# A fused two-layer hybrid network: Down products in two banks, one value projection moved, and the scan stage reordered

**Trace summary.** How to read it: one execution, slowest core, us unless ns; L and a number is a source line. 1 busy time by engine, 2 the same in 40 slices (tenths; PEclk the granted TensorE clock), 3 DMA queues, 4 the chain that set the end, 5 groups by cost and what they waited for, 6 DMA issues and landing times.

```text
span 1105.1 us, 16075 instructions
## 1 busy us (share of the span) xinstructions
PE 1039.6 (94%) x6100; PEld 419.5 (38%) x6100; DVE 740.2 (67%) x1196; ACT 683.6 (62%) x1144; POOL 169.8 (15%) x119
## 2 busy tenths in 40 slices
PE   9799999988999999999999999999999979999998
PEld 5233333335433333333333334443334323334443
DVE  2688327346999999999999721034899997971110
ACT  4787525346088888888888774357676855724331
POOL 0222631006000001000000000000333341440000
PEclk9999999999999999999999999999999999999999
DMA  8000000038870321303000000000000000000000
GB/s 274 1 1 1 0 1 0 0 125 239 264 135 3 66 43 26 64 4 65 8 4 7 9 1 1 0 1 0 1 0 1 1 0 1 1 10 1 9 10 9
DMA packets 30243, 38.37 MB, mean 35 GB/s; under 512 B 7004, under 2 KB 21340, under 8 KB 29784
## 3 DMA queue, kind: packets, MB, share of 16 engines
q1 hardware_dynamic: 30168, 37.36, 13.1%
HBM read 23.23 MB, written 13.86 MB: 34 GB/s over the span
## 4 chain that ended last, share of the span: by engine, by line
PE 60%; DVE 13%; ACT 7%; issue 2%; DVEq 0%; ACTq 0%
PE PS L1536 17%; PE PS L1059 10%; PE PS L1035 6%; DVE ffn L947 6%; ACT arena L1069 3%; PE PS L1521 2%; PE PS L1524 2%; PE PS L937 2%; PE PS L1547 2%; DVE PS L1084 2%; PE PS L1603 2%; PE PS L1101 1%; ACT arena L1075 1%; PE PS L1713 1%; PE PS L1002 1%
## 5 line engine op out<-in xcount | busy, mean ns | idle before, releaser
L1069 ACT ACTIVATE arena<-PS 128x384 f32<-128x384 f32 (+1 forms) x512 | 257.9, 547 | 81.5 <-PE PS L1035 68.9
L947 DVE CUSTOM_DVE_ANT_0 ffn<-PS,XP 128x1024 bf16<-128x1024 f32 x256 | 301.3, 1217 | 6.7 <-PE PS L937 5.0
L937 PE MATMUL PS<-arena 48*128 48x512 bf16 (+3 forms) x704 | 172.3, 323 | 5.6 <-DVE MX L947 5.5
L1035 PE MATMUL PS<-arena 50*128 50x512 bf16 (+3 forms) x640 | 169.2, 317 | 1.7 <-ACT arena L1069 1.7
L1059 PE MATMUL PS<-arena 128*32 128x256 f32 x2048 | 162.1, 392 | 1.4 <-ACT arena L1080 0.5
L1566 ACT ACTIVATE arena<-PS,w_scl 128x512 f32<-128x512 f32 x64 | 43.6, 687 | 125.8 <-PE PS L1536 125.6
L1536 PE MATMUL PS<-arena,w_h1T 128*128 128x512 f32 x256 | 115.4, 594 | 0.3 <-DVE arena L1575 0.3
L1536 PE MATMUL PS<-arena,w_h2T 128*128 128x512 f32 x256 | 115.0, 594 | 0.0
L1035 PEld LDWEIGHTS PS<-arena 50*128 50x128 bf16 x640 | 49.4, 93 | 101.6 <-ACT arena L1069 65.9
L1750 DVE TENSOR_TENSOR_SCAN arena<-arena 128x512 f32<-128x512 f32 x64 | 81.6, 1275 | 2.7 <-ACT arena L1734 2.5
L1536 PEld LDWEIGHTS PS<-arena,w_h1T 128*128 128x128 f32 x256 | 48.3, 190 | 59.4 <-issue 54.0
(11 more groups left out here) (233 smaller groups left out, 1575.7 us busy)
## 6 DMA issues: line engine op xcount, KB each, us to landing
arena<-scr SPq DMA_DIRECT2D x64, 192.0 KB, 5.4
scr<-arena SPq DMA_DIRECT2D x16, 384.0 KB, 4.6
scr<-arena SPq DMA_DIRECT2D x16, 256.0 KB, 4.2
scr<-arena SPq DMA_DIRECT2D x16, 128.0 KB, 3.0
XP<-xT SPq DMA_DIRECT2D x1, 1024.0 KB, 4.9
w_h1T<-h1T SPq DMA_DIRECT2D x1, 1024.0 KB, 7.2
w_h2T<-h2T SPq DMA_DIRECT2D x1, 1024.0 KB, 8.4
out_xT<-XR SPq DMA_DIRECT2D x4, 256.0 KB, 2.2
```

The costliest lines, as they stand in the source:

```text
L937: mm = t.matmul(PS[:, bank, k0 - lo:k1 - lo], packed(m, g, v, slice(q * P, (q + 1) * P), KP), packed(m, g, 2 + v, slice(k0, k1), KP), star ...
L947: v.tensor_tensor_reduce(JUNK[:, u % 2, :], PS[:, bank:bank + 2, :].rearrange("p a b -> p (a b)"), STRIP[:, at:at + S], 1.0, -3.0e38, ALU. ...
L1035: mm = t.matmul(PS[:, score_bank(T, i), at:at + b_ - a_], packed(n, g, 2 + v, slice(kt * P, (kt + 1) * P), KP + MROWS), packed(n, g, v, sl ...
L1069: nc.scalar.activation(PT[:, T % 2, score_head(T, i), a0_:a1_], PS[:, score_bank(T, i), a0_:a1_], ACT.Exp).then_inc(s_free, 1)
```

**Timings so far.**

| | before |
|---|---|
| time, median of 3 runs | 1106.72 us |
| the profiled execution's own time | 1106.86 us |
| its span | 1105.1 us |
| TensorE (PE) busy | 1039.6 us, 94% |
| VectorE (DVE) busy | 740.2 us, 67% |
| ScalarE (ACT) busy | 683.6 us, 62% |
| GpSimd (POOL) busy | 169.8 us, 15% |
| granted TensorE clock, mean | 0.995 |
| chain that ended last | PE 60%, DVE 13%, ACT 7% of the span |

**Task.**

```python
x = x + dilated_window_attention(ln(x))   # 16 heads, window +-16 in steps of 2
x = x + ffn0(ln(x))                       # silu(x Wg) * (x Wu), then Wd; hidden 384
x = x + gated_scan(ln(x))
x = x + ffn0(ln(x))
x = x + decayed_full_attention(ln(x))     # 16 heads, low-rank k and v
x = x + ffn1(ln(x))                       # silu(x W1) * (x W2), gelu(h H1), gelu(h H2), W3; hidden 512
x = x + state_space_scan(ln(x))           # 128 channels x 16 states, conv, group norm, gates
x = x + ffn1(ln(x))
```

```python
h = exp(dt * A) * h + dt * B * x
y = sum(h * C, states);  s = mean(h * sigmoid(sg), channels)
```

**Modification.** In the layer-0 FFN the second chunk's Down products go into bank 4 and the first's into bank 5, and both wait for the same count of residuals. In the first attention the second part of the next chunk's value projection (the fifth block) stands behind the values of the window before, and three unread products stand in its place in the first chunk. In the scan schedule: LN7 of chunk 3 swaps banks 0 and 1, with the wait for its affine result moved one tick later and a wait for its logarithm ahead of the first up product; the passes of steps 32 and 47 go ahead of the step's products, and those of 11 and 20 directly behind them; the state products go behind such passes; GpSimd's first addition of step 31 waits for the drive of step 32; the eviction of z and the decays of chunk 2 stand one step earlier.

```diff
@@ -417,10 +417,12 @@
                         a0_project_pe(t, c - 1, (0, 1))
                     if c > 0 and w == 4:
                         a0_project_pe(t, c - 1, (2, 3))
-                    if c + 1 < NCH and w == 4:
-                        a0_v_pe(t, c + 1, 1)
+                    if c == 0 and w == 4:
+                        unread_pe(t, 3, 6)
                 if n > 0:
                     a0_values_pe(t, n - 1)
+                if c + 1 < NCH and w == 4:
+                    a0_v_pe(t, c + 1, 1)
             a0_project_pe(t, NCH - 1, (0, 1, 2, 3))
 
         def a0_square_act(a, c):
@@ -585,9 +587,9 @@
                 if j == 0:
                     t.wait_ge(ln_free, ln_count(k, NCH - 1))
                 stage = (1, 3)[use]
-                t.wait_ge(x_ready, 1 + NCH * stage + c)
+                t.wait_ge(x_ready, 1 + NCH * stage + (c - j))
                 for b in range(NJ0):
-                    mm = t.matmul(PS[:, 4, :], ffn0[:, 2 * HID0 + b * P:2 * HID0 + (b + 1) * P], F0_H[:, j, b, :],
+                    mm = t.matmul(PS[:, 5 - j, :], ffn0[:, 2 * HID0 + b * P:2 * HID0 + (b + 1) * P], F0_H[:, j, b, :],
                                   start=(b == 0), stop=(b == NJ0 - 1))
                 mm.then_inc(f0_y, 1)
             with t.Fori(0, NCH // 2) as i:
@@ -621,9 +623,9 @@
                 if natural:
 
                     dst = XR[:, bass.ds((c - j) * CH, S)].rearrange("p (a two) -> p a two", two=2)[:, :, j]
-                    v.tensor_tensor(dst, PS[:, 4, :], XP[:, chunk(c)], ALU.add).then_inc(x_ready, 1)
+                    v.tensor_tensor(dst, PS[:, 5 - j, :], XP[:, chunk(c)], ALU.add).then_inc(x_ready, 1)
                 else:
-                    v.tensor_tensor(XR[:, chunk(c)], PS[:, 4, :], XR[:, chunk(c)], ALU.add).then_inc(x_ready, 1)
+                    v.tensor_tensor(XR[:, chunk(c)], PS[:, 5 - j, :], XR[:, chunk(c)], ALU.add).then_inc(x_ready, 1)
             with v.Fori(0, NCH // 2) as i:
                 up(i * 2, 0)
                 up(i * 2 + 1, 1)
@@ -1514,12 +1516,14 @@
                 if k < 4:
                     if k == 0:
                         t.wait_ge(ln_free, 1 + (late_count(LN5[c // 2], c % 2) if i < NCH else chunk_count(LN8[c])))
-                        if i == 4:
-                            t.wait_ge(ln_free, 1 + chunk_count(LN7[3]))
                     x = XN[:, chunk(c)]
+                    if g == 4 * F1_TICKS + 1:
+                        t.wait_ge(ln_free, 1 + chunk_count(LN7[3]))
                     ring_free(t, i, 2 * k)
                     t.matmul(PS[:, ring_bank(i, 2 * k), :], w1T[:, k * P:(k + 1) * P], x, start=True,
                              stop=True).then_inc(f1_gate, 1)
+                    if g == 4 * F1_TICKS:
+                        t.wait_ge(ln_log, chunk_root(LN7[3]))
                     ring_free(t, i, 2 * k + 1)
                     t.matmul(PS[:, ring_bank(i, 2 * k + 1), :], w2T[:, k * P:(k + 1) * P], x, start=True,
                              stop=True).then_inc(f1_gu, 1)
@@ -1718,8 +1722,6 @@
             if u + 1 < NU:
                 inputs_pe(t, u + 1)
             outputs_pe(t, u)
-            if u % 4 == 0 and u > 0:
-                states_pe(t, u // 4 - 1)
 
         def decay_act(a, u0):
 
@@ -1809,6 +1811,8 @@
         def step_pool(g, u):
 
             behind_scan(g, u)
+            if u == 2 * DS - 1:
+                g.wait_ge(m_dbx, u + 2)
             if u % 4 == 3:
                 pair_pool(g, u // 4, 0)
             elif u % 4 == 0 and u >= 4:
@@ -1917,7 +1921,7 @@
             return ticks_by(u) - (0 if u in IDLE_STEPS else 2 if u in DOUBLE_STEPS else 1), ticks_by(u)
 
         TAIL = ticks_by(NU - 1)
-        TICKS_LEAD = (7, 25, 36, 50)
+        TICKS_FIRST, TICKS_LEAD = (32, 47), (7, 11, 20, 25, 36, 50)
         assert ticks_by(19) == 3 * F1_TICKS and ticks_by(37) == 4 * F1_TICKS
         LN5_TICK = 16
 
@@ -1945,9 +1949,13 @@
             inputs_pe(t, 0)
 
             for u in range(NU):
+                if u in TICKS_FIRST:
+                    f1_pe(t, *ticks(u))
                 step_pe(t, u)
                 if u in TICKS_LEAD:
                     f1_pe(t, *ticks(u))
+                if u % 4 == 0 and u > 0:
+                    states_pe(t, u // 4 - 1)
                 if u == 1:
                     t.wait_ge(x_f1, 2)
                     chunk_center_pe(t, 1, 3, XR)
@@ -1996,11 +2004,11 @@
                     chunk_center_pe(t, 0, 3, XR)
                 if u == 41:
                     t.wait_ge(ln_free, 1 + chunk_count(LN6[3]))
-                    chunk_center_pe(t, 3, 0, XN)
+                    chunk_center_pe(t, 3, 1, XN)
                     t.wait_ge(x_m, 2)
                     chunk_var_pe(t, LN8[0], 0, 6)
                 if u == 42:
-                    chunk_var_pe(t, LN7[3], 3, 1)
+                    chunk_var_pe(t, LN7[3], 3, 0)
                 if u == 44:
                     m_project_pe(t, 3, 0, 2)
                 if u == 45:
@@ -2012,7 +2020,7 @@
                     chunk_center_pe(t, 1, 3, XR)
                 if u == 50:
                     chunk_var_pe(t, LN8[1], 1, 6)
-                if u not in TICKS_LEAD:
+                if u not in TICKS_FIRST and u not in TICKS_LEAD:
                     f1_pe(t, *ticks(u))
                 if u == 3 * DS - 1:
                     f1_pe(t, ticks_by(u), ticks_by(u) + PAUSE)
@@ -2107,7 +2115,6 @@
                 if u == 29:
                     m_x_silu_act(a, 2)
                     m_softplus_act(a, 2)
-                if u == 30:
                     m_evict_z_act(a, 2)
                     decay_act(a, 32)
                 if u == 32:
@@ -2121,10 +2128,10 @@
                 if u == 40:
                     chunk_square_act(a, LN8[0], 0, 3)
                 if u == 41:
-                    chunk_square_act(a, LN7[3], 3, 0)
+                    chunk_square_act(a, LN7[3], 3, 1)
                     chunk_root_act(a, LN8[0], 0, 6)
                 if u == 42:
-                    chunk_root_act(a, LN7[3], 3, 1)
+                    chunk_root_act(a, LN7[3], 3, 0)
                 if u == 44:
                     m_evict_xdt_act(a, 3)
                     m_z_silu_act(a, 2)
@@ -2207,7 +2214,7 @@
                 if u == 42:
                     chunk_scale_dve(v, LN8[0], 0, 3, XN)
                 if u == 43:
-                    chunk_affine_dve(v, LN7[3], 3, 0)
+                    chunk_affine_dve(v, LN7[3], 3, 1)
                 if u == 45:
                     m_conv_dve(v, 3)
                 if u == 46:
```

**Estimate beforehand.** TensorE, busy for 1039.6 of 1105.1 us, was taken as the bound, so only its waits could be won. The terms summed to 10.5 us plus some tenths, giving 1096 us, range 1091.5 to 1101.

**Effect.** The edit saved 1.4% of the run time.

| | before | after |
|---|---|---|
| median | 1106.58 us (4 runs, 1104.39 to 1108.14) | 1091.31 us (4 runs, 1089.96 to 1093.07) |
| ratio to before | | 0.9859, 95% interval 0.9843 to 0.9875 |
| span of the profiled execution | 1105.1 us | 1088.2 us |
| granted TensorE clock, mean | 0.995 | 0.999 |

What follows compares the result with a forecast made beforehand.

Steps and rivals of the forecast that it cites:

- Layer-0 FFN, minus 4.0 us: Layer-0 FFN: a second bank removes four 1.0 us waits of Down products for VectorE, and nothing else; minus 4.0 us.
- 1 us of idle and 1 us of slowed products: First attention, before the fifth block's value projection: values issued first cut TensorE's idle time and slowed products; minus 2.0 us.
- At most 4.9 us at the pause; VectorE must keep up, so I count 3.5 us: Scan, chunk 3's norm: first gate and up pair runs before the affine norm ends; at most 4.9 us, counted 3.5.
- Pass 47, 1 us; later state products, additions and decays, zero to 1 us: Scan: pass 47 ahead of its step covers 1.65 us of waiting, counted 1 us; the other reorderings zero to 1 us.
- The rival: Scan: VectorE becomes the limit, and reordered passes and decays delay TensorE beyond the first gains; about 1109 us, slower 0.03.

**Why the time fell by more than forecast.**

**The main cause** is that TensorE, busy for 94% of the span, no longer stands at its waits in the layer-0 FFN, at the pause of the scan (steps 43 and 44) and at step 47, nor for as long at step 32, and that little of this is taken back behind. With the norm of chunk 3 in swapped banks alone (so that a first gate and up pair runs ahead of that norm's end) the kernel took 1101.1 us against 1106.6; with two banks for the Down products alone 1102.4; with the scan's order alone 1103.0; with the first attention's move alone 1106.1. The four differences add up to 13.7 us, and the whole change measures 15.3, equal within the intervals (each single ratio is uncertain by 0.11 to 0.17%, some 1.2 to 1.9 us).

**The clock's share.** Executions at the same granted clock can be compared: at 0.997 the kernel before took 1103.93 to 1104.42 us (eight executions) and the changed one 1092.53 and 1093.07. That is 11.5 us; the other 3.8 us of the 15.3 are half clock that the changed kernel has less of. Between the two profiled executions the half clock is worth 5.9 us of the 16.9, an estimate from the leads: 1.1 at the start, 1.6 in the first attention, 1.6 at 656 us and 1.6 at the pause. Only the last is tied to the change by a run.

**"Layer-0 FFN, minus 4.0 us"**: right in mechanism, too small. The four waits of 1.0 us are gone. From the first Down product to the next Up product it took 6.39 us and now 5.15, 1.24 us each time, since a restart also loses the overlap with the product before. Between the traces, with this part alone as in the whole, that is 4.9 us.

**"1 us of idle and 1 us of slowed products" in the first attention, minus 2.0 us**: the number came out, 2.1 us between the traces and 2.2 with that part alone, but by luck. With only the Down products changed, and the attention's wait of 2.25 us still there, the same stretch gained 1.6 us, since no half clock followed. The move itself is worth 0.6 us: 0.3 in the first chunk, where 1.56 us of unread products fill most of the wait, and 0.3 in the later ones. Both traces with the move have a new wait of 0.8 and 1.2 us for a load in the second attention, which none of the six traces without it has and which takes this back; that the move causes it is not shown. In the time that part alone gives 0.5 us (2.0 faster to 0.7 slower).

**"At most 4.9 us at the pause; VectorE must keep up, so I count 3.5 us"**: this discount was a wrong step. With the swap of banks alone the traces part by 4.94 us there, the full bound. Before, VectorE had itself stood idle for 2.6 us behind the pause, waiting for the pass that TensorE held back, so it came forward with it. Of the 4.9 us, 1.6 was the half clock behind the wait: with unread products in the wait, the two products of the pass ran at full clock and that much was gained, though the wait's end stayed where it was. The kernel before showed it (two records of the pass in 2.04 us, where a pair takes 1.02 at full clock).

**"Pass 47, 1 us; later state products, additions and decays, zero to 1 us"**: the largest error. The order alone is worth 3.1 us by its ratio (1.9 to 4.3). Step 47 gives 1.6 to 1.7 us, its whole wait of 1.65. The steps before the pause give 1.5 us: 0.5 from the order of the passes alone and about 1.0, at step 32, from holding back one GpSimd addition and issuing decays earlier. With the passes alone TensorE gained nothing at step 32, and a wait of 1.17 us took the place of the one of 1.64: there VectorE was the limit. A VectorE operation that had taken 1.63 us beside that addition takes 0.69 us when it is held back, but the scan instruction that then meets the addition takes 1.97 us in place of 1.23: 0.2 us of VectorE's time in all. VectorE's wait of 0.75 us for the decays goes. So the traces give most of the 1.0 us to the decays; neither was tried without the other. The Trainium skill, "SBUF — State Buffer", section "SBUF: two separate sides", says that a VectorE operation with two SBUF inputs and a GpSimd operation that reads SBUF exclude each other for a whole instruction. This case's durations agree to 0.2 us: the operation that took 1.63 us started 0.18 us behind an addition of 1.27 us and ended 0.54 us behind its end, where alone it takes 0.69.

**The sum**: too little by 0.9 us for Down, 1.4 for the pause and 1.6 for the scan's order, 3.9 of the 4.7 us between the forecast gain of 10.6 and the measured 15.3. It had no term for half clock in unchanged code, which with the new wait for a load brings 1.9 us between the two traces. The time fell just below the forecast range (1091.31 against 1091.5), and the clock decided on which side of that bound an execution fell: the two at 0.997 lie inside the range, the two at 0.999 and 1.000 below it. The rival, that VectorE would become the limit and the reordered passes cost more than the first stages give, did not come about: VectorE was the limit at step 32, but there the change brings VectorE's own work forward.

**What to carry to other kernels.**

Where one engine is busy for nearly the whole span, sum its waits in full, and ask of each whether the engine that ends it is itself waiting for work that comes forward with the change; here it was, and no discount was due. Add what follows each wait: the lost overlap of the restart and the products at half clock. Before crediting a change with a faster stretch, look whether the same stretch is also faster in a kernel that leaves it alone. When a GpSimd operation slows a VectorE instruction, ask what it will meet if it is moved: here 0.9 us was won at one instruction and 0.7 us lost at the next.

**What the runs showed of the hardware.**

- The same wait is followed by half clock in some executions and not in others. Behind the wait of 2.25 us in the first attention, unchanged in six of the kernels profiled, the denominators took 1.72 us in three traces (before, the norm's banks alone, the passes alone) and 0.96 in three (Down alone, the scan's order alone, the pause filled). Behind the 3.94 us at the pause the clock was halved in all five that have it empty.
- Stretches at half clock also came where TensorE was busy: at 656 us with 3.40 us of 3.40 busy. What brings them there was not isolated.
- The executions of one kernel lie apart by their granted clock: the kernel before took 1103.9 to 1104.4 us at 0.997, 1105.6 to 1106.9 at 0.995 and 1106.6 to 1107.2 at 0.994.
- A change's local gain can vanish in the time: with the first attention's move alone 2.2 us were won in the trace, 1.6 of them the clock's, and then lost to a wait for a load (1.2 us) and to half clock elsewhere (2.6 us). The lead by instruction resolves what the median cannot.
- VectorE's scalar_tensor_tensor of 128x512 f32 took 1.63 to 1.64 us beside a GpSimd addition and 0.69 without; its tensor_tensor_scan of the same size 1.97 beside one, and 1.21 to 1.35 in the kernel before.
